# A logic-tower recommender on one core: the MIX layer as seven block products over halves of the batch

## The diff under test

MIX becomes seven block products: output halves times input halves (the "and" and the "or" hidden layer) with the batch's two halves as columns, so that each matmul has 256 columns; a product has 4 weight tiles of 24 matmuls. Weight sums come from accumulating DMAs, sums of activations and the adding up of z's four blocks from VectorE, and ScalarE opens the blocks. The rest of z is added by eight DMAs between places in SBUF instead of VectorE; ScalarE scales the two "not" fields. The gathers of fields that do not remain get a row number past the table, and the gather skips such rows. The weighted adds all stand in OR's part of VectorE's program, and the four transpositions stand behind weight tiles 2, 4, 5 and 7 of MIX (before: 10 to 13 of 16).

```diff
+MIX_ORDER = (0, 1, 5, 2, 4, 3, 6)
+MIX_BANKS = {0: (0, 0), 2: (0, 0), 5: (0, 2), 1: (1, 0), 3: (1, 0), 4: (1, 2), 6: (1, 2)}
+MIX_BEGINS = (0, 1, 5, 4)
...
+    MIX_P = KT // 2
+    W_TOP1 = W_MIX + MIX_P * N_PROD
...
-    REM_FIRST = 60
-    N_REM = NF * BT
+
+    REM_ADDS = dict(zip(range(58, 72), (3, 0, 3, 3, 2, 3, 2, 3, 2, 3, 2, 3, 2, 1)))
+    LAST_ROW = table.shape[0] - 1
+    PAST = float(2 ** 20)
...
+        rest = fld[:, 0, :, :]
+        second = fld[:, 1, :, :]
+        rem_turn = fld[:, 5, :, :]
+        z = fld[:, 4, :, :]
+        w_four = fld[:, 3, :, :].rearrange("p (q k) b -> p q (k b)", k=2)
...
+        def batch_half(v, n):
+            return v[:, :, n * B // 2:(n + 1) * B // 2]
+
+        def mix_b(kh, n, h):
+
+            return batch_half(acc[:, kh, KH * h:KH * (h + 1), :], n)
+
+        def mix_source(i, h):
+
+            if i == 3:
+                return mix_b(1, 1, h), -1.0
+            if i == 5:
+                return mix_b(1, 0, h), 1.0
+            return mix_b(0, 1 if i == 4 else 0, h), -1.0 if i == 0 else 1.0
...
+        def mix_bank(i, m):
+            of, first = MIX_BANKS[i]
+            return mm[:, of, first + m // 2, m % 2 * B // 2:(m % 2 + 1) * B // 2]
...
-                gather(rem_rows[:, bt, :], table, field_rows_i[:, bt, f:f + 1], rem_in[bt])
+                pool.indirect_dma_start(rem_rows[:, bt, :], None, table,
+                                        bass.IndirectOffsetOnAxis(ap=field_rows_i[:, bt, f:f + 1], axis=0),
+                                        bounds_check=LAST_ROW, oob_is_err=False).then_inc(rem_in[bt], 16)
...
+                if f == 5:
+                    for p in range(MIX_P):
+                        add_to_chain(MIX, 1, p)
...
+            def add_to_rest(of, m):
+                pool.dma_start(flat(rest[:, 2 * m:2 * m + 2, :]), flat(of[:, 2 * m:2 * m + 2, :]),
+                               accum_op=ALU.add).then_inc(rest_in, 16)
+
+            pool.wait_ge(four_in, 16 * MIX_P)
+            for p in range(MIX_P):
+                pool.dma_start(as_pair(w_four[:, p, :]), mix_weight(1, 0, p), accum_op=ALU.add).then_inc(four_added, 16)
+            pool.wait_ge(nots_scaled, KT)
+            for m in range(KT // 2):
+                add_to_rest(second, m)
+            for p in range(MIX_P):
+                add_to_chain(MIX, 2, p)
+            pool.wait_ge(rem_turned, BT)
+            pool.wait_ge(rest_in, 16 * KT // 2)
+            for m in range(KT // 2):
+                add_to_rest(rem_turn, m)
+            for p in range(MIX_P):
+                add_to_chain(MIX, 3, p)
...
-            for k in range(2 * KT):
-                t, x = W_MIX + k, X_MIX + k // 2
-                pe.wait_ge(w_ready, t + 1)
-                if k % 2 == 0:
-                    pe.wait_ge(x_ready, x_count(x))
-                for j, m in enumerate(ORDER):
-                    if k == 0:
-                        pe.wait_ge(or_finished, j + 1)
-                    ins = three(mm[:, set_of(m), m % KH, :], t % RING, cols_of(m // KH, m % KH),
-                                x_hi[:, x % RING, k % 2, :], x_lo[:, x % RING, k % 2, :], k == 0, k == 2 * KT - 1)
-                    if k == 0 and j == 0:
-                        ins.then_inc(used, 1)
-                    if k == 2 * KT - 1:
-                        ins.then_inc(mix_done, 1)
-                if k < 2 * KT - 1:
+            def mix_banks_free(i):
+                if i in (1, 4, 5):
+                    pe.wait_ge(or_finished, {1: 6, 4: KT, 5: 4}[i])
+                elif i in (2, 3):
+                    pe.wait_ge(z_begun, KH if i == 2 else 2 * KH)
+                elif i == 6:
+                    pe.wait_ge(z_added, 4)
+
+            for i in MIX_ORDER:
...
+                mix_banks_free(i)
+                for p in range(MIX_P):
+                    t, x = mix_pair(i, p), mix_x(i, p // 2)
+                    pe.wait_ge(w_ready, t + 1)
+                    if p % 2 == 0:
+                        pe.wait_ge(x_ready, x_count(x))
+                    for half in range(2):
+                        k = p % 2 * 2 + half
+                        for m in range(KH):
+                            first = p == 0 and half == 0
+                            if i == 0 and first and m % 2 == 0:
+                                pe.wait_ge(or_finished, m // 2 + 1)
+                            ins = three(mix_bank(i, m), t % RING, cols_of(half, m), by_half(x_hi, x)[:, k, :],
+                                        by_half(x_lo, x)[:, k, :], i in MIX_BEGINS and first and m % 2 == 0,
+                                        p == MIX_P - 1 and half == 1)
...
+            act.wait_ge(x_ready, x_count(X_OR + KT - 1))
+            for a, of in enumerate((rest, second)):
+                for m in range(KT // 2):
+                    to = flat(of[:, 2 * m:2 * m + 2, :])
+                    act.activation(to, to, ACT.Copy, scale=rem_t[:, a:a + 1]).then_inc(nots_scaled, 1)
...
+            def begin_z(i, mh, n):
+
+                act.wait_ge(used, mix_pair(i, MIX_P - 1) + 1)
+                if i == 0:
+                    act.wait_ge(rem_stored, 16 * BT)
+                for m in range(KH):
+                    c = mh * KH + m
+                    act.activation(z_block(mh, n)[:, m, :], mix_bank(i, m), ACT.Identity, bias=mix_bias[:, c:c + 1],
+                                   scale=-1.0 if mh == 0 else 1.0).then_inc(z_begun, 1)
...
+            step(dve.tensor_scalar(rem_rows_f, ids_f, -PAST, None, ALU.add))
             link(dve.tensor_tensor(rem_e[:, :], remains, no_not, ALU.mult))
+            link(dve.tensor_tensor(rem_rows_f, rem_rows_f, rem_e[:, :].unsqueeze(1).to_broadcast([P, BT, NF]), ALU.mult))
+            dve.tensor_scalar(field_rows_i[:, :, :], rem_rows_f, PAST, None, ALU.add).then_inc(rows_ready, 1)
...
-            def weight_nots(m):
-                t0, t1 = flat(fld[:, 0, 2 * m:2 * m + 2, :]), flat(fld[:, 1, 2 * m:2 * m + 2, :])
-                dve.tensor_scalar(t0, t0, rem_t[:, 0:1], None, ALU.mult).then_inc(mix_step, 1)
-                dve.wait_ge(mix_step, m + 1)
-                dve.scalar_tensor_tensor(t0, t1, rem_t[:, 1:2], t0, ALU.mult, ALU.add).then_inc(not_mixed, 1)
-
-            rem_turn = flat(fld[:, 5, :, :]).rearrange("p (t k b) -> p t k b", t=BT, k=KT)
-
             def turn_rem(bt):
                 dve.wait_ge(rem_back, 16 * Q)
-                dve.transpose(rem_turn[:, bt, :, :].rearrange("p k (g r) -> p g k r", g=Q),
+                dve.wait_ge(x_ready, x_count(X_OR + KT - 1))
+                to = rem_turn[:, :, bt * P:(bt + 1) * P]
+                dve.transpose(to.rearrange("p k (g r) -> p g k r", g=Q),
                               rem_rows[:, bt, :].rearrange("p (g c k) -> p g k c", g=Q, k=KT)).then_inc(rem_turned, 1)
-
-            def add_rem(bt):
-                dve.wait_ge(not_mixed, KT // 2)
-                dve.wait_ge(rem_turned, bt + 1)
-                to = z_base[:, :, bt * P:(bt + 1) * P]
-                dve.tensor_tensor(to, to, rem_turn[:, bt, :, :], ALU.add).then_inc(rem_mixed, 1)
...
-                if t >= REM_FIRST:
-                    rem_add(2 * (t - REM_FIRST))
-                    rem_add(2 * (t - REM_FIRST) + 1)
-
-            for k in range(2 * KT):
-                t = W_MIX + k
+                for r in range(REM_ADDS.get(t, 0)):
+                    rem_add(sum(REM_ADDS[u] for u in REM_ADDS if u < t) + r)
...
+            def add_to_z(step, mh, n, i=None):
+
+                dve.wait_ge(z_begun, KH if step == 1 else 4 * KH)
+                if step > 1:
+                    dve.wait_ge(z_added, step - 1)
+                if i is None:
+                    dve.wait_ge(rest_in, 16 * KT)
+                else:
+                    dve.wait_ge(used, mix_pair(i, MIX_P - 1) + 1)
+                to = z_block(mh, n)
+                dve.tensor_tensor(to, to, rest_block(mh, n) if i is None else mix_banks(i),
+                                  ALU.subtract if i is not None and (mh, n) == (0, 1) else ALU.add).then_inc(z_added, 1)
...
+            for t in range(W_MIX, W_TOP1):
+                _, i, p = weight_of(t)
+                j = t - W_MIX
                 split_w(t)
-                if k % 2 == 0:
-                    split_x_plain(X_MIX + k // 2, flat(acc[:, k // KT, k % KT:k % KT + 2, :]))
-                r = 2 * (t - REM_FIRST)
-                if r < N_REM:
-                    rem_add(r)
-                    rem_add(r + 1)
-                if k in (2, 3, 4, 5):
-                    weight_nots(k - 2)
-                if k in (10, 11, 12, 13):
-                    turn_rem(k - 10)
-                if k in (11, 12, 13, 14):
-                    add_rem(k - 11)
-                if k == 10:
+                if p % 2 == 0:
+                    split_mix_x(i, p // 2)
+                if j in (1, 3):
+                    make_mix_t(1, j // 2)
+                if j in (8, 9):
+                    make_mix_t(2, j - 8)
+                if j in (12, 13):
```

(226 more changed lines are left out.)

17 lines of the change are left out of this document (7 added, 10 removed).

## The computation

```python
x_not = take(field_vectors, not_idx, axis=1)                    # not_idx = [2, 3]
t = tanh(relu(x_not @ Wn1 + bn1) @ Wn2 + bn2)
iv = field_vectors.at[:, not_idx, :].set(t)
def pair_fuse(pairs, W1, b1, W2, b2):
    v = concatenate([take(iv, pairs[:, 0], axis=1), take(iv, pairs[:, 1], axis=1)], axis=-1)
    return relu(v @ W1 + b1) @ W2 + b2
and_out = pair_fuse(and_pairs, Wa1, ba1, Wa2, ba2)              # [[0, 1], [2, 3]]
or_out = pair_fuse(or_pairs, Wo1, bo1, Wo2, bo2)                # [[4, 5]]
remaining = 1.0 - processed                                     # fields 6 and 7 remain
z = (and_out.sum(1) + or_out.sum(1) + einsum('bfh,f->bh', iv, remaining)) / count
h = maximum(concatenate([z, dense_ctx], 1) @ W_top1 + b_top1, 0.0)
y = maximum(h @ W_top2 + b_top2, 0.0) @ W_top3
```

## The kernel as it stood

| | |
|---|---|
| median of 3 runs | 533.12 us (532.54 to 533.32) |
| the profiled execution | 533.61 us, span 531.8 us |
| TensorE busy | 526.3 us (99%) |
| VectorE / ScalarE / GpSimd busy | 397.0 / 229.6 / 247.9 us |
| MIX's matmuls on TensorE | from 411.4 to 499.3 us |
| TensorE busy from 411.4 to 440 us | 28.13 of 28.60 us |
| TensorE busy from 440 to 499.3 us | 59.30 of 59.30 us |
| VectorE busy in these two stretches | 26.63 of 28.60 us, 35.83 of 59.30 us |
| a transposition of the rest's sum on VectorE | 2.12 us |
| granted TensorE clock, every slice | 9 (90% or more) |

### Its profile

One profiled execution on the slowest core, in us unless ns is written; L12 is line 12 of the kernel. 1 busy time (PEld: TensorE's weight loads), 2 busy tenths in 40 slices (PEclk: granted clock), 3 DMA queues, 4 the chain that ended last, 5 costly groups with the idle time before them and its releaser, 6 DMA issues.

```text
span 531.8 us, 6183 instructions
## 1 busy us (share of the span) xinstructions
PE 526.3 (99%) x2407; PEld 437.5 (82%) x2407; DVE 397.0 (75%) x379; ACT 229.6 (43%) x253; POOL 247.9 (47%) x195
## 2 busy tenths in 40 slices
PE   8999999999999999999999999999999999999998
PEld 7987888888888888888888888888888878888885
DVE  5868899967788797756868886878783994684742
ACT  3635436665366544444355354232323523222422
POOL 5354828258416795580634868854552730000000
PEclk9999999999999999999999999999999999999999
DMA  6997878468496967675644454988885779332200
GB/s 197 356 247 114 169 217 210 117 124 183 149 301 163 228 154 131 120 156 91 172 143 149 149 165 127 323 289 308 296 268 199 245 270 251 135 116 80 80 1 0
DMA packets 38048, 95.64 MB, mean 180 GB/s; under 512 B 4534, under 2 KB 5174, under 8 KB 38018
## 3 DMA queue, kind: packets, MB, share of 16 engines
q0 software_dynamic: 20480, 54.74, 41.0%
q1 hardware_dynamic: 17250, 40.40, 23.2%
q10 hardware_dynamic: 288, 0.09, 0.1%
HBM read 93.12 MB, written 2.10 MB: 179 GB/s over the span
## 4 chain that ended last, share of the span: by engine, by line
PE 92%; DMA 3%; DVE 2%; ACT 2%; issue 1%; POOL 1%; DVEq 0%; ACTq 0%
PE mm L541 30%; PE mm L542 30%; PE mm L543 30%; DMA fld<-table,field_rows_i 2%; PE mm L552 1%; DMA fld<-table,rows_i 1%; ACT acc L853 1%; POOL fld L457 1%; DVE fld L1129 0%; ACT w_hi L748 0%; DMA fld<-setup_ints 0%; PE mm L728 0%; DVE fld L1136 0%; DVE w_lo L919 0%; DVE x_lo L1153 0%
## 5 line engine op out<-in xcount | busy, mean ns | idle before, releaser
L541 PE MATMUL mm<-x_hi,w_hi 128*128 128x512 f32 (+1 forms) x760 | 293.1, 386 | 1.1 <-DVE x_lo L1153 0.5
L543 PE MATMUL mm<-x_hi,w_lo 128*128 128x512 f32 (+1 forms) x760 | 292.3, 385 | 0.0
L542 PE MATMUL mm<-x_lo,w_hi 128*128 128x512 f32 (+1 forms) x760 | 292.3, 385 | 0.0
L541 PEld LDWEIGHTS mm<-x_hi,w_hi 128*128 128x128 f32 x760 | 142.8, 188 | 30.7 <-issue 2.3
L543 PEld LDWEIGHTS mm<-x_hi,w_lo 128*128 128x128 f32 x760 | 142.8, 188 | 28.4
L542 PEld LDWEIGHTS mm<-x_lo,w_hi 128*128 128x128 f32 x760 | 142.8, 188 | 28.0
L457 POOL DMA_INDIRECT nat<-table,quarter_rows x96 | 133.9, 1394 | 63.0 <-DVE fld L993 35.9
L748 ACT ACTIVATE w_hi<-w_ring 128x1024 fp32r<-128x1024 f32 x69 | 73.1, 1062 | 180.2 <-PE mm L543 173.2
L919 DVE TENSOR_TENSOR w_lo<-w_ring,w_hi 128x1024 fp32r<-128x1024 f32 x69 | 84.2, 1221 | 65.2 <-ACT w_hi L748 65.1
L457 POOL DMA_INDIRECT fld<-table,field_rows_i x32 | 50.0, 1562 | 41.0 <-DVE fld L1129 33.8
L993 DVE STREAM_TRANSPOSE fld<-nat 128x1024 f32<-128x1024 f32 x24 | 51.7, 2153 | 4.6 <-DMA nat<-table,quarter_rows 4.6
(11 more groups left out here) (114 smaller groups left out, 294.8 us busy)
## 6 DMA issues: line engine op xcount, KB each, us to landing
w_ring<-Wa SPq DMA_DIRECT2D x24, 512.0 KB, 4.6
w_ring<-Wo SPq DMA_DIRECT2D x24, 512.0 KB, 5.2
w_ring<-Wn SPq DMA_DIRECT2D x16, 512.0 KB, 4.7
w_sum<-Wn POOLq DMA_DIRECT2D x12, 512.0 KB, 6.0
w_sum<-Wa POOLq DMA_DIRECT2D x12, 512.0 KB, 6.0
w_ring<-Wt SPq DMA_DIRECT2D x5, 512.0 KB, 3.6
w_sum<-Wn SPq DMA_DIRECT2D x4, 512.0 KB, 6.3
w_ring<-Wn POOLq DMA_DIRECT2D x4, 512.0 KB, 9.2
```

Source lines behind the costliest of these rows:

```text
L541: pe.matmul(bank, wh, xh, start=first, stop=False, skip_group_check=True)
L542: pe.matmul(bank, wh, xl, start=False, stop=False, skip_group_check=True)
L543: return pe.matmul(bank, wl, xh, start=False, stop=last, skip_group_check=True)
```

## A guess before measuring

TensorE, busy for 99% of the span, was taken to bound the kernel: 533.1 - 6.3 (MIX's matmuls) + 2.4 (idle from VectorE's load and the sum's late return) = 529.2 us, between 526.3 and 532.6 us; faster 0.78.

## On the chip

New time over old: 1.052, so slower.

The changed kernel takes 561.6 us (median of four runs, 557.3 to 564.4) beside 533.2 us for the kernel before: 1.052 times, 95% interval 1.044 to 1.059. It is slower by 28 us.

The account below looks back on a forecast made before the run.

Parts of the forecast that it names:

- A half-width matmul costs 0.12 us, so MIX's matmuls go from 86.9 to 80.6 us.: MIX on TensorE: 384 matmuls of 512 columns become 672 of 256 at 0.120 us a step, taking 6.3 us away.
- VectorE is nearly a second bound in MIX and gives back 2 to 3 us.: MIX: about 79 us of VectorE work in 80.6; 2 to 3 us idle TensorE covers this and the sum's late return.
- the 6.3: MIX: the us saved on TensorE by going from 86.9 us of long matmuls to 80.6 us of short ones.
- The rest's sum returns 15 to 22 us after the last add, 2 to 9 us into MIX.: Trip through DRAM: 6.0 us stores, 2.1 us issues, 6.4 to 14.1 us landing; last add put 13 us ahead of MIX.
- The low end of the forecast: Return of the rest's sum through DRAM: 15 us after the last add, 2 us into MIX, with loads landing in 6.4 us.
- the forecast's own figure: MIX: the rest's sum must be back about 5 us in, if the fourth tile's low part is not to be late.
- The skipped gathers free DMA time that TensorE didn't wait for.: Gathers that are skipped: they free DMA time, but TensorE didn't wait for it; no term in the 529.2 us sum.
- Slower, if VectorE stands still at the head of its queue: 534.8 us.: Rival in MIX: sum lands late, VectorE has no slack, TensorE idles 8 us, 534.8 us; chance of slower 0.13.

## Review

### Why the prediction was wrong

The main cause is that VectorE's program, which runs in order and feeds TensorE, now stands still at two places for transfers of GpSimd's DMA queue. In OR the change put four accumulating weight transfers of 512 KB into that queue ahead of a gather: VectorE waited 11.7 us for it, and TensorE idled 9.4 us. In MIX it moved the transpositions of the rest's sum from behind tile 10 of 16 to behind tile 2 of 28, where the sum is not yet back: its way through DRAM took 25.7 us from the last weighted add, 23.1 before, when 6.8 us were to spare. There VectorE waited 11.2 us and TensorE 11.1 us. The fall of the clock behind the holes cost some 6 us more. With the rest's trip through DRAM and the DMA additions left out, and the weight accumulations moved behind the gathers, while VectorE kept all its work, the kernel took 537.9 us instead of 561.6. With the trip alone put back, its stores right behind those accumulations, it took 556.5. Moving the transpositions later, with a round of weight sums issued earlier, was no cure: the change puts 24 accumulating transfers of 512 KB into the queue beside OR and MIX, and TensorE then stood still for 18.4 us (20.8 with the OR accumulations spread as well) for weight sums of that queue.

- *A half-width matmul costs 0.12 us, so MIX's matmuls go from 86.9 to 80.6 us.* Right: 0.119 us a step in the changed kernel. The Trainium skill, "TensorE: Matmul & The Clock Gate", section "Back-to-back issue gap", puts an isolated step at N / 2.4 + 2.5 ns, 109 ns for 256 columns and 216 for 512; the traces show 120 and 226, about 10 ns more at either width, and the measurement decides here.
- *VectorE is nearly a second bound in MIX and gives back 2 to 3 us.* This held in part. With the trip and the DMA additions left out and the accumulations behind the gathers, MIX took 86.5 us, 4.5 of them idle behind VectorE's splits. VectorE's load, around the four transpositions, accounts for 1.7 us of these; the other 2.8 us followed waits of VectorE for ScalarE, which the sum did not have. Against 87.9 us before, 1.4 us of the 6.3 remained.
- *The rest's sum returns 15 to 22 us after the last add, 2 to 9 us into MIX.* This step failed. The last add ended 7 us ahead of MIX, not 13, as VectorE came out of OR without its lead; the trip took 25.7 us; the transposition started 18.5 us into MIX and TensorE idled 11.1 us. The low end of the forecast was never open: the transposition waits for all four loads, so of the landings in the trace before only the longest, 14.1 us, could be counted on. And a return 9 us into MIX was already 4 us too late by the forecast's own figure, yet late return and VectorE's load together were priced at 2 to 3 us.
- *The skipped gathers free DMA time that TensorE didn't wait for.* This is the larger failure: what the change does to OR was put at nothing. Skipped gathers with nothing ahead of them did land faster (a median of 2.6 us from 330 to 349 us, 6.7 before), but the change also set four accumulations among them and all 32 weighted adds into OR. MIX started 15.4 us late. With the four accumulations spread over the gathers the kernel took 554.2 us. With the trip and the DMA additions left out, moving them from among the gathers to behind the last one brought MIX's start from 423.6 to 416.0 us.
- *Slower, if VectorE stands still at the head of its queue: 534.8 us.* The mechanism of this rival is what happened, but it counted 8 us of idle at one place. Measured were 11.1 us there, 9.4 us in OR and 1.7 us at a third stall in MIX, where a plain weight load landed late. The fall of the clock behind the holes was not in the sum.

The queue's order shows in OR: the last of the four accumulations landed at 392.7 us, and the four gathers of skipped rows issued behind them at 392.9 to 393.5 us, 0.2 us apart, the first of them 12 us after its issue. In the run with the trip put back, four stores landed 16.7 us after the last issue with four accumulations ahead of them, against 6.6 us in the changed kernel. The Trainium skill, "DMA: Bandwidth & Descriptors", section "Queues, rings and completion order", says for SyncE's and ScalarE's queues that each DMA engine consumes descriptors in ring order, and that an engine takes turns between queues. The trace agrees, for GpSimd's queue too: two weight loads on the other queue, issued at 378.9 and 379.3 us behind all four accumulations, landed at 385.9 and 389.9 us, ahead of the last two (390.1 and 392.7). But these loads were slow as well: they took 7.0 and 10.6 us, against 3.2 and 6.4 for the two issued at 395 us, and the DMA share was 1.01 while the gather waited and 0.98 while the stores did. So the runs do not tell how much of the delay is the queue's order and how much the load on the engines, neither here nor in MIX, where the share is over 1.0 from 430 to 500 us. A kernel with all of the computation and a mended order was not run, nor was the skipping of rows by itself.

### What to carry to other kernels

A saving on the bounding engine is worth only what its feeders can follow: ask of each transfer that the feeder's program waits for what else stands in the same queue ahead of it, and whether it is needed before or after that. A trip that was back in time can be too late once the wait for it is moved forward: take its whole length, from the last input to the last landing, from the trace before. When work is moved from a compute engine to DMA, add up the queue from the first transfer to the last that someone waits for; moving one wait later only uncovers the next. And price the stage from which work or waits were moved, not only the stage that the change is about.

### What was not expected of the hardware

GpSimd itself stood still when much was queued. In the changed kernel, after the four loads of the rest and three accumulations, it sat for 11.9 us without a wait that the profile shows. With the accumulations spread and the transpositions late it sat for 12.75 us at the same place, and six transfers later for 8.13 us. That the queue was full is my reading of it; no run tested it. Additions by DMA between two places in SBUF took a median of 18.3 us to land for 512 KB in the changed kernel. Its accumulating weight loads took 13.7 and 18.8 us by the medians of two groups of OR and MIX, and 5.9 us in the NOT layers. From 430 to 500 us the DMA engines were as busy as they can be shown (a share over 1.0) at only some 230 GB/s, where OR before reached 294 GB/s at 0.86. In the run that left the trip and the DMA additions out, the accumulations spread, the granted clock was 0.72 over the 6 us that followed a stall of 2.6 us in OR; after one of 2.3 us later in OR it stayed at 1.00.
